# Cross-attention on eight cores: score maxima of two heads in one reduction, scores in a ring of three single banks, exponentials of 512 columns

### Which function is being tuned?

```python
q = (x @ wq + bq).reshape(B, Sq, H, D).transpose(0, 2, 1, 3)      # Sq = 256, H = 16, D = 8
k = (y @ wk + bk).reshape(B, -1, H, D).transpose(0, 2, 1, 3)      # 1601 keys
v = (y @ wv + bv).reshape(B, -1, H, D).transpose(0, 2, 1, 3)
scores = jnp.einsum('bhqd,bhkd->bhqk', q, k) / jnp.sqrt(jnp.asarray(D, x.dtype))
attn = jax.nn.softmax(scores, axis=-1)
out = jnp.einsum('bhqk,bhkd->bhqd', attn, v)
out = out.transpose(0, 2, 1, 3).reshape(B, Sq, E)
return out @ wo + bo
```

### Which lines change?

Each M unit's two half-units (two heads, 64 rows each) go to the two banks of one of two double banks, and one reduction of 128x2x512 takes both maxima, where two of 128x512 did. Scores of a step go to two banks out of a ring of three, each two heads wide, with a semaphore count for each half, and the exponential of a step is two activations of 512 columns. Keys, values and shifts now take turns in the ring of three; transposes of heads and the projection (N, W) take single banks of the double ones, and an M unit always starts on an even bank. TensorE's matmuls of a unit keep their order. Counts of the semaphores elsewhere follow (not shown).

```diff
@@ -490,9 +490,10 @@
         o_rows = s.sb("o_rows", [P, TB, D])
         o_cols = s.sb("o_cols", [P, S])
 
-        score_ps = [s.ps(f"score{i}", [P, QH * S]) for i in range(2)]
+
+        side = [s.ps(f"side{i}", [P, 2 * BANK]) for i in range(2)]
+        ring = [s.ps(f"score{i}", [P, BANK]) for i in range(3)]
         o_ps = s.ps("o", [P, BANK])
-        side = [s.ps(f"side{i}", [P, BANK]) for i in range(3)]
 
         sem = s.sem
         spare_full, o_cleared, v9_done = sem("spare_full"), sem("o_cleared"), sem("v9_done")
@@ -523,25 +524,34 @@
             return (c // (TB * (KCH - 1)), c % TB, c // TB % (KCH - 1)) if c < UNITS_PER_GROUP - 1 else None
 
 
-        banks = side + [score_ps[i][:, j * BANK:(j + 1) * BANK] for i in range(2) for j in range(2)]
+        banks = [pair[:, j * BANK:(j + 1) * BANK] for pair in side for j in range(2)] + [bank[:] for bank in ring]
+        PAIRED = 2 * len(side)
+        FIRST = (1, 0)
         first_scores = stream.index(("scores", 0, 0))
 
         def walk():
 
-            use, early, fill, bank_of = 0, 0, 0, {}
+
+            use, turn, fill, bank_of = 0, 0, 0, {}
             for i, u in enumerate(stream):
-                if u[0] in ("scores", "values"):
+                if u[0] == "values":
                     yield u, use, None
+                elif u[0] == "scores":
+                    yield u, use, [PAIRED + (turn + half) % len(ring) for half in range(2)]
+                    turn += 2
                 elif u[0] in ("Glow", "Klow"):
                     yield u, use, bank_of[(u[0][0], *u[1:])]
-                elif i < first_scores and u[0] != "M":
-                    bank_of[u] = len(side) + early % (len(banks) - len(side))
+                elif u[0] == "M":
+                    fill += fill % 2
+                    yield u, use, fill % PAIRED
+                    fill += 2
+                elif i > first_scores and u[0] in "NW":
+                    yield u, use, fill % PAIRED
+                    fill += 1
+                else:
+                    bank_of[u] = PAIRED + turn % len(ring)
                     yield u, use, bank_of[u]
-                    early += 1
-                else:
-                    bank_of[u] = fill % len(side)
-                    yield u, use, bank_of[u]
-                    fill += 1 + (u[0] == "M")
+                    turn += 1
                 use += u[0] in SPARE
 
         def pv_before(step):
@@ -651,33 +661,44 @@
 
                 pe.matmul(to[:, 0:at.stop - at.start], a.minus_ident[:], high, start=False, stop=True, skip_group_check=True).then_inc(low_full, 1)
 
-            def tops(u, bank, i):
+            def tiles_of(u):
+                here = top_unit(u[2])
+                return [(here[0], here[1])] if here else [(p, qt) for qt in range(TB) for p in range(QP)]
+
+            def may_top(u, bank):
 
                 what, n, c = u
-                b, h0 = heads_of(n)
-                here = top_unit(c)
-                tiles = [(here[0], here[1])] if here else [(p, qt) for qt in range(TB) for p in range(QP)]
+                b, here = heads_of(n)[0], top_unit(c)
                 at, width = (BANK * here[2], BANK) if here else (NK - REST_W, REST_W)
-                if i == 0 and n == 0:
-                    pe.wait_ge(first_q_done, tiles[-1][0] + 1)
+                if n == 0:
+                    pe.wait_ge(first_q_done, tiles_of(u)[-1][0] + 1)
                     for p in range(QP):
                         if not here or p == here[0]:
                             pe.wait_ge(first_k_done, first_tiles.index((p, (at + width - 1) // BANK)) + 1)
                             if not here:
                                 pe.wait_ge(first_k_done, first_tiles.index((p, at // BANK)) + 1)
-                elif i == 0 and c == 0:
+                elif c == 0:
                     a.keys_placed(pe, n)
                     if n == 1 or n % NQ == 0:
                         for side_of in a.q4_in[b]:
                             pe.wait_ge(side_of, a.QUERIES_PLACED)
-                if bank in last:
-                    pe.wait_ge(*last[bank])
-                last[bank] = reader(u, i)
+                for half in range(2):
+                    if bank + half in last:
+                        pe.wait_ge(*last[bank + half])
+                    last[bank + half] = reader(u)
+
+            def tops(u, bank, i):
+
+                what, n, c = u
+                b, h0 = heads_of(n)
+                here = top_unit(c)
+                at, width = (BANK * here[2], BANK) if here else (NK - REST_W, REST_W)
                 rows = slice(HALF * i, HALF * i + HALF)
-                for j, (p, qt) in enumerate(tiles):
-                    mm = pe.matmul(side[bank][:, j * width:(j + 1) * width], q4[b][rows, h0 // 2 + p, qt * P:(qt + 1) * P],
+                for j, (p, qt) in enumerate(tiles_of(u)):
+                    mm = pe.matmul(banks[bank + i][:, j * width:(j + 1) * width], q4[b][rows, h0 // 2 + p, qt * P:(qt + 1) * P],
                                    k4[n % SLOTS][rows, p, at:at + width], start=True, stop=True)
-                mm.then_inc(max_full, 1)
+                if i == 1:
+                    mm.then_inc(max_full, 1)
 
             def fill_side(u, to):
                 what, n, c = u
@@ -723,40 +744,42 @@
                         mm = pe.matmul(to[:, t * D:(t + 1) * D], o_cols[:, t * P:(t + 1) * P], wo[:], start=True, stop=True)
                 mm.then_inc(spare_full, 1)
 
-            def may_score(step):
+            def may_score(step, bank, half):
                 g, t = divmod(step, KT)
-                if t == 0:
+                if t == 0 and half == 0:
                     pe.wait_ge(shift_in[g % 2], SHIFT_ROWS_IN * (g // 2 + 1))
-                if step >= 2:
-                    pe.wait_ge(probs_done, step - 1)
-                else:
-                    for bank in range(2):
-                        pe.wait_ge(*last[len(side) + 2 * step + bank])
-
-            def score(step, p, i):
+                if bank in last:
+                    pe.wait_ge(*last[bank])
+                last[bank] = (probs_done, 2 * step + half + 1)
+
+            def score(step, p, i, bank):
                 g, t = divmod(step, KT)
                 b, h0 = heads_of(g)
                 n = keys_of(t)
-                rows, cols = slice(HALF * i, HALF * i + HALF), slice(i * BANK + p * S, i * BANK + (p + 1) * S)
-                return pe.matmul(score_ps[step % 2][0:n, cols], k4[g % SLOTS][rows, p, t * P:t * P + n],
+                rows = slice(HALF * i, HALF * i + HALF)
+                return pe.matmul(banks[bank][0:n, p * S:(p + 1) * S], k4[g % SLOTS][rows, p, t * P:t * P + n],
                                  q4[b][rows, h0 // 2 + p, :], start=True, stop=True)
 
-            def scores(step):
-                may_score(step)
+            def scores(step, to):
+                for half in range(2):
+                    may_score(step, to[half], half)
                 for p in range(QP):
-                    for i in range(2):
-                        mm = score(step, p, i)
-                mm.then_inc(score_full, 1)
-
-            def tops_and_scores(u, bank, step):
-
+                    for half in range(2):
+                        mm = score(step, p, FIRST[half], to[half])
+                        if p == QP - 1:
+                            mm.then_inc(score_full, 1)
+
+            def tops_and_scores(u, bank, step, to):
+
+                may_top(u, bank)
                 tops(u, bank, 0)
-                may_score(step)
-                score(step, 0, 1)
-                score(step, 1, 1)
-                score(step, 0, 0)
-                tops(u, (bank + 1) % len(side), 1)
-                score(step, 1, 0).then_inc(score_full, 1)
+                may_score(step, to[0], 0)
+                score(step, 0, FIRST[0], to[0])
+                score(step, 1, FIRST[0], to[0]).then_inc(score_full, 1)
+                may_score(step, to[1], 1)
+                score(step, 0, FIRST[1], to[1])
+                tops(u, bank, 1)
+                score(step, 1, FIRST[1], to[1]).then_inc(score_full, 1)
 
             def values(step):
                 g, t = divmod(step, KT)
@@ -841,16 +865,17 @@
                                            src.rearrange("p (t d) -> p t d", d=HD1))
                     ins.then_inc(v9_done, 1)
 
-            def exps(step):
+            def exps(step, src):
                 n = keys_of(step % KT)
-                act.wait_ge(score_full, step + 1)
                 before = step - NPB
                 if before >= 0 and before % KT == KT - 1:
                     act.wait_ge(o_full, before // KT + 1)
                 elif before >= 0:
                     act.wait_ge(pv_done, pv_before(before + 1))
-                act.activation(probs[step % NPB][0:n, :], score_ps[step % 2][0:n, :], ACT.Exp,
-                               scale=float(HD1) ** -0.5).then_inc(probs_done, 1)
```

(41 more changed lines are left out.)

### What did one profiled run look like?

The page is one execution under the profiler, slowest core; times in us unless marked ns, Lnnn a source line. Parts: engine busy times, 40 slices in busy tenths (PEclk is TensorE's granted clock), DMA queues, the critical chain, the costliest instruction groups (busy, mean ns, idle before and its releaser), DMA issues. The chain is left out here.

```text
span 451.0 us, 8749 instructions; the slowest of 8 cores (441.6 to 451.0 us)
## 1 busy us (share of the span) xinstructions
PE 414.1 (92%) x3236; PEld 291.8 (65%) x3236; DVE 310.3 (69%) x712; ACT 262.1 (58%) x488; POOL 134.8 (30%) x192
## 2 busy tenths in 40 slices
PE   8999899999999999884999998899979998879995
PEld 8438355545445554333788887689757987658984
DVE  5474367989999999105565665777988565998544
ACT  3563367777777778883443532364557852489522
POOL 4549722460730300002500000200657200973010
PEclk9995579999999999996799999699979999999999
DMA  4322440532622300003951000000000000000000
GB/s 105 102 49 60 81 88 13 135 73 56 128 56 47 72 5 1 3 0 100 272 162 32 1 2 0 1 1 1 1 1 0 1 2 1 1 1 0 1 2 23
DMA packets 19163, 19.01 MB, mean 42 GB/s; under 512 B 11159, under 2 KB 16328, under 8 KB 19122
## 3 DMA queue, kind: packets, MB, share of 16 engines
q1 hardware_dynamic: 15410, 12.06, 10.2%
q0 software_dynamic: 3712, 6.41, 6.9%
HBM read 11.84 MB, written 0.79 MB: 28 GB/s over the span
## 5 line engine op out<-in xcount | busy, mean ns | idle before, releaser
L910 DVE TENSOR_REDUCE a1m_maxima<-a1m_side 128x1 f32<-128x512 f32 (+1 forms) x208 | 126.7, 666 | 27.8 <-PE a1m_side L678 27.2
L852 ACT ACTIVATE a1m_probs<-a1m_score 128x1024 f32<-128x1024 f32 (+1 forms) x104 | 106.3, 1024 | 29.3 <-PE a1m_score L741 28.6
L678 PE MATMUL a1m_side<-a_k,a_q 64*128 64x512 f32 (+1 forms) x256 | 77.4, 427 | 0.1
L741 PE MATMUL a1m_score<-a_q,a_k 64*128 64x256 f32 (+1 forms) x416 | 73.1, 312 | 0.9 <-DMA a_q<-a1m_shift_rows 0.9
L678 PEld LDWEIGHTS a1m_side<-a_k,a_q 64*128 64x128 f32 x256 | 39.9, 194 | 43.5 <-issue 20.7
L772 PE MATMUL a1m_o<-a1m_probs,a_v 128*9 128x256 f32 (+1 forms) x832 | 64.8, 384 | 2.8 <-ACT a1m_oT L859 1.5
L741 PEld LDWEIGHTS a1m_score<-a_q,a_k 64*128 64x128 f32 (+1 forms) x416 | 46.8, 183 | 8.9 <-issue 7.1
L2031 ACT ACTIVATE arena<-e_score,e_bias_s,e_inverse_s 128x128 f32<-128x128 f32 (+1 forms) x64 | 30.1, 489 | 6.7 <-DVE e_bias_s L2173 6.5
L341 POOL DMA_DIRECT2D a_k<-a_k_hi x28 | 14.3, 519 | 63.0 <-ACT a1m_shift_rows L827 58.3
L1746 POOL TENSOR_TENSOR e_inverse_s<-e_norms_s,t_minus_half 128x8 f32<-128x8 f32 x16 | 26.6, 1666 | 14.6 <-DVE e_norms_s L2149 14.1
L1741 POOL TENSOR_TENSOR e_rstd_s<-e_var_s,t_minus_half 128x2 f32<-128x2 f32 x8 | 5.6, 701 | 78.7 <-DVE e_var_s L2063 78.6
(11 more groups left out here) (316 smaller groups left out, 876.3 us busy)
## 6 DMA issues: line engine op xcount, KB each, us to landing
arena<-in_L_ffn_W_dram POOLq DMA_DIRECT2D x16, 128.0 KB, 4.2
m_wqkv<-in_L_ffn_wqkv_dram SPq DMA_DIRECT2D x2, 768.0 KB
a_k<-a_k_hi SPq DMA_DIRECT2D x28, 50.0 KB
a_k<-a_k_hi POOLq DMA_DIRECT2D x28, 50.0 KB, 2.4
a_k<-a_k_lo POOLq DMA_DIRECT2D x28, 50.0 KB, 3.3
a_k<-a_k_lo SPq DMA_DIRECT2D x28, 50.0 KB
m_w<-in_L_ffn_W_dram SPq DMA_DIRECT2D x1, 1364.0 KB, 8.0
a_ctx<-in_ctx_dram SPq DMA_DIRECT2D x2, 576.0 KB
```

Of the source, the lines that this page charges most:

```text
L678: mm = pe.matmul(side[bank][:, j * width:(j + 1) * width], q4[b][rows, h0 // 2 + p, qt * P:(qt + 1) * P], k4[n % SLOTS][rows, p, at:at + w ...
L741: return pe.matmul(score_ps[step % 2][0:n, cols], k4[g % SLOTS][rows, p, t * P:t * P + n], q4[b][rows, h0 // 2 + p, :], start=True, stop=True)
L852: act.activation(probs[step % NPB][0:n, :], score_ps[step % 2][0:n, :], ACT.Exp, scale=float(HD1) ** -0.5).then_inc(probs_done, 1)
L910: dve.tensor_reduce(to, from_, X, ALU.max).then_inc(max_done, 1)
```

### How fast was the old version?

| | |
|---|---|
| median of 3 runs (lowest, highest) | 456.34 us (450.35, 456.61) |
| profiled execution | 452.85 us, span of its slowest core 451.0 us |
| span of the other cores | 441.6 to 446.4 us |
| busy over the span | TensorE 92%, VectorE 69%, ScalarE 58%, GpSimd 30% |
| busy from 80 to 170 us | TensorE 87.3 us, VectorE 83.6, ScalarE 68.8 |
| busy from 170 to 200 us | TensorE 28.0 us, VectorE 12.5, ScalarE 25.5 |
| ScalarE's copy of 128x256 (L859) | 367 ns |
| weight loads near 185 us | values at 184.23 us, the next scores at 184.78 |

### What did the forecast say?

The prediction took TensorE's unchanged order to bound units at 1.22 us, and ScalarE's exponentials the steps after 182 us. Its terms, -2 + 1.5 + 2.5 = +2 us on 456.3, partly repaid, gave 457.5 us, range 450 to 464.

### Did it help?

New time over old: 1.0098, so slower.

Over 20 runs each the kernel after has a median of 456.07 us and the kernel before 453.02 us. The ratio of after to before is 1.0098, 95% interval 1.0063 to 1.0134, which on 453.02 us is 4.4 us (2.9 to 6.1) slower. In some runs of either kernel one or more cores show a lower clock and a longer time (up to 489.09 us), and the ratio leaves these runs out. The forecast was 457.5 us, about 1 us above the 456.3 us that it started from.

A forecast was written before the change was run, and what follows sets the result against it.

The forecast's parts named there:

- TensorE's own instructions set the 1.22 us of a unit: Units with maxima, 80 to 170 us: TensorE's unchanged order fills each unit's 1.22 us, 0.67 to the values plus 0.55.
- VectorE's saving: VectorE's maxima: merging two reductions into one saves about 0.08 us of overhead a unit, 1.0 us a group of 13.
- The rival: Ahead of TensorE's maxima: the 0.43 us is a real wait, all 104 units shrink 0.08 us, 8 us; no separate chance given.
- 0.2 to 0.3 us a group recovered at the borders: Group borders: only stalls there, 0.4 us each at most, can be recovered; 8 groups give 2 us in all.
- The turn after the heads' transposes leaves half a pair unused: Maxima after the heads' transposes: they wait for the previous reduction, about 0.2 us a group, 1.5 us back.
- The tail grows by 0.15 us a step for ScalarE's second overhead: Steps after 182 us: two 512-column exponentials take 1.17 us, 0.15 more a step; 17 steps add 2.5 us.
- The first half's earlier exponentials repay some of it: Exponentials of each step's first half: coming earlier, they repay some of the +2 us, giving 457.5 us.
- The sum: Whole kernel: -2 + 1.5 + 2.5 = +2 us on 456.3, put at 457.5 us after some repayment.

### Why the direction was right, and which terms were not

The kernel became slower by 1.0% (4.4 us of 453.0; interval 2.9 to 6.1), as forecast in direction; the forecast's own difference was 1.2 us. The main cause: with three single banks for scores and two double banks for maxima, TensorE has to wait for banks that the old layout had free, in two places. The first is the tail, the last group's steps, which have no maxima beside them (19.50 us before, 22.34 after): filling the two halves of a step one after the other took 2.03 us off it. The second stands among the maxima: moving the heads' transposes and the projection out of the double banks took 0.55 to 1.07 us off each of five measured groups (3.6 us together). With both edits the kernel ran at 0.9932 of the kernel before (0.9887 to 0.9976), so nothing else in the change costs as much as they do.

A unit, below, is the maxima, scores and values of one step; 13 of them make up most of a group.

1. *TensorE's own instructions set the 1.22 us of a unit, so VectorE's saving is worth little.* Right. With VectorE reading half of the columns in the kernel before, 0.76 us of work a unit in place of 1.24, the units stayed at 1.22 us and the groups within 0.08 us. With two reductions in place of the merged one in the changed kernel, the groups grew by only 0.07 to 0.15 us. The rival, that the 0.43 us of idle time put down to VectorE is a real wait worth 8 us, is refuted by the run with half of the columns. That VectorE itself saves something was right too: in the first group, where reductions queue up behind each other, four pairs of 512 columns took 4.86 us before and four merged ones 4.62 after, 0.06 us less a unit where 0.08 was forecast. The first line is core 2 before, the second core 1 after:

```profile
50.23 4.86 DVE L910 TENSOR_REDUCE a1m_maxima<-a1m_side 128x1 f32<-128x512 f32 x8
```

```profile
50.45 4.62 DVE L935 TENSOR_REDUCE a1m_maxima<-a1m_side 128x2 f32<-128x1024 f32 x4
```

   The Trainium skill's "Perfetto Trace Analysis", section "Identifying the Most-Contended Engine", says that the busy share of matmuls is no good measure of how close a kernel is to its limit, because pipelined instructions look smaller in the trace, and that the share of weight loading should be used. From 80 to 170 us of the kernel before, weight loads were busy for 45.4 of 90 us and TensorE was the limit of a unit all the same, so here the spacing of its own instructions, 0.67 and 0.55 us, was the better witness.

2. *0.2 to 0.3 us a group recovered at the borders, 2 us in all.* Too large: about 0.1 us a group.

3. *The turn after the heads' transposes leaves half a pair unused, about 0.2 us a group, 1.5 us in all.* The mechanism was right and the size too small by more than half. The step from the transposes to the next maxima went from 0.37 to 0.91 us, and the groups fell by 0.55 to 1.07 us when the transposes left the double banks. The miss: I didn't work out when the pair comes free. VectorE holds it for a whole 1.22 us reduction, and the transposes take only 0.37 us of TensorE's time, so the maxima behind them come 0.5 us early. One group of the five has two such waits, as the transposes of the output rows take a single bank too.

4. *The tail grows by 0.15 us a step for ScalarE's second overhead, 2.5 us.* The size was near (2.84 us), the mechanism wrong: that is luck. Two exponentials of 512 columns take 1.08 us in sequence, not the 1.17 that I made from a lone copy of 256 columns, because their ends overlap; alone, in the kernel before, they lengthened the tail by 0.49 us. The 1.31 us step comes from the ring: a step needs two of three banks, so its scores don't start before the first exponential of the step before is done (0.60 us), and the 0.71 us from there to the next exponential, most of it TensorE's filling, stands in line with ScalarE's work rather than beside it. The edit that gave back 2.03 us takes away the wait for both banks and signals the first half one matmul earlier, and which of the two counts for more is not shown. The Trainium skill's "ScalarE: Activation LUTs", section "What ACT_TABLE_LOAD costs", gives an activation with immediate operands 186 ns plus 0.833 ns a column and back-to-back ones an overlap of about 93 ns; an estimate from it makes the pair 93 ns dearer than one of 1024 columns. This trace has 1.08 us for the pair against 1.025 for the one, 0.055 more, somewhat less.

5. *The first half's earlier exponentials repay some of it (the step from +2 to about +1 us).* No run shows this: the units stayed at 1.22 us in the changed kernel.

6. *The sum.* Terms 3 and 4 were right in sign and term 3 undersized by over 2 us; that and the recovered time of term 2 are what the forecast lacks against 4.4 us. The direction was partly luck as well: with 0.5 us, the measured price of the second exponential, in place of 2.5, the forecast's own sum would have been -2 + 1.5 + 0.5 = 0. That 457.5 us lies so near the measured 456.07 owes something to its base too, 456.3 us from three runs, where twenty gave 453.02.

What stays open: with both waits gone, the five groups and the tail together take 0.8 us more than before, and the runs say 3.1 us less. Part of that is the slowest core, which sets the time: over the same runs the median of all cores' spans was 443.2 us against 444.3, only 1.1 less. The rest is not placed. The first group's time (from the first copy of shift rows to the second) went from a median of 26.79 us to 23.03 in one profile each, but it ranges over about 23 to 27 us in both layouts: in the old layout with half of the columns reduced, five of eight cores had 23.1 us and three 26.5 to 26.7; in the changed kernel with two reductions the median was 25.52. In the kernel before it goes with the granted clock from 42 to 67 us: 23.6 us on the two cores at 1.00, 26.7 to 26.9 on the four at 0.80. By the windows (columns: stretch; its length; busy us of PE, PEld, DVE, ACT, POOL with counts; granted clock; DMA share; GB/s), core 0 before, then core 1 after:

```profile
42.00:47.00 5.00, 3.44 (x9) 1.50 (x8) 1.95 (x4) 2.22 (x4) 5.00 (x7) 0.89 0.36 59
47.00:52.00 5.00, 4.95 (x18) 2.75 (x17) 2.24 (x5) 2.49 (x5) 5.00 (x10) 0.50 0.61 117
42.00:67.00 25.00, 23.31 (x167) 12.65 (x169) 15.39 (x30) 15.21 (x19) 14.06 (x22) 0.80 0.50 77
```

```profile
42.00:47.00 5.00, 3.44 (x9) 1.26 (x10) 2.48 (x3) 2.07 (x3) 5.00 (x7) 1.00 0.30 43
47.00:52.00 5.00, 4.42 (x30) 2.23 (x30) 3.06 (x4) 4.20 (x8) 5.00 (x10) 1.00 0.50 114
42.00:67.00 25.00, 22.61 (x199) 12.01 (x199) 17.53 (x20) 18.03 (x34) 16.89 (x27) 1.00 0.42 79
```

From 47 to 52 us core 0 had a granted clock of 0.50, the lower level (1.2 GHz), after 5 us in which TensorE was busy for 3.44; core 1 was as busy and kept 1.00 (2.4 GHz). From 42 to 67 us core 0 got 167 matmuls done and core 1 199, and their first groups took 26.84 and 23.03 us. The clock in this stretch was below 1.00 on 6 of 8 cores before, 4 of 8 after, 2 of 8 with both waits gone, but also on only 3 of 8 in the old layout with half of the columns reduced. So the old layout reaches the fast level too, and one profile each doesn't settle whether the new one keeps the clock up more often.

### What carries over to other kernels?

Before an overhead is shaved from one engine, measure the limiting engine by the spacing of its own instructions in a stretch where the other has nothing to do; a cheap test is to let the suspect do half of its work. When banks are redealt, count for each consumer how many steps may be in flight: here a step that needed two of three banks stood in line with its reader (1.31 us), and waiting for, filling and signalling the halves one by one brought it to 1.14. A side task that takes half of a paired buffer can cost the wait for the reader's whole instruction (0.5 us here); the pool with single banks had no such cost, though the tail grew by 0.40 us when only this was moved.

### What did the runs show of the hardware that I had not expected?

- A reported idle of TensorE's weight loading of 0.43 us "<-DVE" was the same in a kernel where the last reduction had ended 0.26 us before that idle time was over. It covers the time in which the last values stream, and the releaser's name can't be trusted there.
- Activations of 512 columns last 596 ns each by their mean, but the next can start about 0.49 us after the one before: four took 2.08 us, two 1.08.
- Queued reductions overlap too: one of 1024 columns lasts 1.226 us but four in a row took 4.62 (one every 1.13), and eight of 512, 0.68 us each, took 4.86 (one every 0.60).
- In the old layout, lengthening ScalarE's part of a step by about 0.06 us (two in 1.08 for one in 1.02, signalled after the second) cost TensorE 0.06 us in some units (1.28 for 1.22): ahead of the values stood a wait for ScalarE of 0.21 us that the unit before the edit did not show.
